# A graph network on one core: GpSimd's loops unrolled, its index copies gone, one addition moved to the Vector engine

### Which function is being tuned?

```python
def _graph_conv(x, src, dst, out_norm_src, in_norm_dst, W, b):
    xn = x * out_norm_src[:, None]
    agg = jax.ops.segment_sum(xn[src], dst, num_segments=N_NODES)
    return (agg * in_norm_dst[:, None]) @ W + b
...
def _transformer_conv(x, src, dst, eattr, Wq, bq, Wk, bk, Wv, bv, We, Ws, bs, H, C, concat):
    q = (x @ Wq + bq).reshape(n, H, C)
    k = (x @ Wk + bk).reshape(n, H, C)
    v = (x @ Wv + bv).reshape(n, H, C)
    e = (eattr @ We).reshape(-1, H, C)
    alpha = jnp.sum(q[dst] * (k[src] + e), axis=-1) / jnp.sqrt(jnp.float32(C))
    m = jax.ops.segment_max(alpha, dst, num_segments=n)
    a = jnp.exp(alpha - m[dst])
    a = a / (jax.ops.segment_sum(a, dst, num_segments=n)[dst] + 1e-16)
    out = jax.ops.segment_sum(a[..., None] * (v[src] + e), dst, num_segments=n)
    out = out.reshape(n, H * C) if concat else jnp.mean(out, axis=1)
    return out + x @ Ws + bs
...
# L0: h = relu(conv(x)); h = relu(conv(h)).   L1: three transformer convolutions with prelu between
x = _layernorm(x + L0(x, src, dst, ...), axis=-1)
x = _layernorm(x + L1(x, edge_attr_32, stack([src, dst]), ...), axis=-1)
```

### What does the change do?

Pool's program is written out: Python loops over the 56 chunks take the place of the hardware loops, every semaphore wait is on a constant, and the indirect DMAs of the five rounds, of phase 0 and of the output take their offsets straight from the index tiles. The copies of index columns, their tiles and semaphores are gone. Phase 0 counts its gathers on a semaphore of its own. The addition of the bias is issued by the Vector engine at the head of its step; in the same step the multiplication of the messages now stands ahead of the layer norm's sum. What is computed is the same.

```diff
--- before.py
+++ after.py
@@ -238,8 +238,6 @@
         gs = [sb(f"gs{b}", [P, T, XW]) for b in range(2)]
         gt = [g[:, :, :].rearrange("p t f -> p (t f)")[:, 0:HC] for g in gs]
-        idxb = [sb(f"idxb{b}", [P, T], I32) for b in range(2)]
-        oidxb = [sb(f"oidxb{b}", [P, T], I32) for b in range(2)]
         hrow = [sb(f"hrow{b}", [P, T, D]) for b in range(2)]
         hd = [sb(f"hd{b}", [P, FS]) for b in range(2)]
         maskF = [sb(f"maskF{b}", [P, FS]) for b in range(2)]
@@ -275,7 +273,7 @@
         mmz, mmd = bank(4), [bank(k) for k in (5, 6, 7)]
@@ -287,7 +285,7 @@
                  "fx_gather fx_scatter "
                  "dve_order pool_order")
         ld = {k: [sem(f"{k}{b}") for b in range(2)] for k in
-              "ld_hrow ld_ea ld_x1 ld_xin gat scat st_xd st_agg st_hn st_hd st_t1 st_t2 st_od".split()}
+              "ld_hrow ld_ea ld_x1 ld_xin got gat scat st_xd st_agg st_hn st_hd st_t1 st_t2 st_od".split()}
         st_x1 = [sem(f"st_x1_{q}") for q in range(4)]
         def settle(eng):
@@ -385,7 +383,7 @@
                     c = 2 * i + b
                     part = bass.ds(c * (NPAD // CH), NPAD // CH)
                     sp.dma_start(ext[part, 0:D], x[part, :]).then_inc(S["ext_stored"], 16)
-                    need(sp, ld["gat"][b], 16 * T * (i + 1))
+                    need(sp, ld["got"][b], 16 * T * (i + 1))
                     sp.dma_start(rows(xd_rows)[:, bass.ds(c * HC, HC)], x1b[b][:, 0:HC]).then_inc(ld["st_xd"][b], 16)
             pairs(sp, PAIRS, xd_body)
@@ -569,25 +567,12 @@
             order(pool.memset(one_t[:, :], 1.0))
             pool.memset(eps_t[:, :], EPS).then_inc(S["pool_consts"], 1)
-            def copy_idx(phase, c, b, idx, before):
-                need(pool, ld["gat"][b], before)
-                pool.tensor_copy(idxb[b][:, :], idx[:, bass.ds(c * T, T)]).then_inc(S["idx_copied"], 1)
-            def gathers(phase, i, b, idx, table, bound, to, width, between=None):
-                c = 2 * i + b
-                base = phase * T * LB
-                need(pool, S["idx_copied"], phase * CH + c + 1)
+            def gathers(phase, c, idx, table, bound, to, width):
                 for t in range(T):
-                    if t == T // 2 and between:
-                        between()
-                    if t == T - 1 and not (isinstance(i, int) and i == PAIRS - 1 and b == 1):
-                        copy_idx(phase, c + 1, 1 - b, idx, base + 16 * T * (i + b))
-                    pool.indirect_dma_start(out=to(b, t)[:, 0:width], out_offset=None, in_=table,
-                                            in_offset=bass.IndirectOffsetOnAxis(ap=idxb[b][:, t:t + 1], axis=0),
-                                            bounds_check=bound, oob_is_err=False).then_inc(ld["gat"][b], 16)
+                    pool.indirect_dma_start(out=to(c % 2, t)[:, 0:width], out_offset=None, in_=table,
+                                            in_offset=bass.IndirectOffsetOnAxis(ap=idx[:, c * T + t:c * T + t + 1], axis=0),
+                                            bounds_check=bound, oob_is_err=False).then_inc(ld["got" if phase == 0 else "gat"][c % 2], 16)
             def opened(r):
@@ -629,14 +614,9 @@
             pool.wait_ge(S["edges_loaded"], 64)
-            copy_idx(0, 0, 0, stage_i[1], 0)
-            def xd_body(i):
-                for b in range(2):
-                    need(pool, ld["st_xd"][b], 16 * i)
-                    gathers(0, i, b, stage_i[1], x, NPAD - 1, lambda b, t: x1b[b][:, t * D:(t + 1) * D], D)
-            pairs(pool, PAIRS, xd_body)
+            for c in range(CH):
+                need(pool, ld["st_xd"][c % 2], 16 * (c // 2))
+                gathers(0, c, stage_i[1], x, NPAD - 1, lambda b, t: x1b[b][:, t * D:(t + 1) * D], D)
             pool.wait_ge(S["ext_stored"], 16 * (CH + 2))
             pool.wait_ge(S["consts_stored"], 16)
@@ -646,26 +626,11 @@
                 idx = stage_i[0] if r == 0 else gi[GI[r]]
                 table, bound, width = (ext, NPAD - 1, XW) if r == 0 else (tab_h1, EPAD + P - 1, D)
-                copy_idx(1 + r, 0, 0, idx, (1 + r) * T * LB)
-                def dense_in(i, b):
-                    need(pool, ld["ld_xin"][b], 16 * (r * PAIRS + i + 1))
-                    need(pool, LS["LA"]["LA_centred"], r * CH + 2 * i + b)
-                    pool.tensor_tensor(yd[0][:, :, :], xin[b][:, :, :], relu_b[1][:, :].unsqueeze(1).broadcast_to([P, T, D]),
-                                       ALU.add).then_inc(S["d_y"], 1)
-                def gc_body(i):
-                    for b in range(2):
-                        first = isinstance(i, int) and i == 0 and b == 0
-                        need(pool, S["gc_msg"], r * CH + 2 * i + b - 1)
-                        gathers(1 + r, i, b, idx, table, bound, lambda b, t: gs[b][:, t, :], width,
-                                None if first else lambda: dense_in(i - 1 + b, 1 - b))
                 if r == 0:
                     pool.wait_ge(S["prepared"], 1)
-                pairs(pool, PAIRS, gc_body)
-                dense_in(PAIRS - 1, 1)
+                for c in range(CH):
+                    need(pool, S["gc_msg"], r * CH + c - 1)
+                    gathers(1 + r, c, idx, table, bound, lambda b, t: gs[b][:, t, :], width)
                 fix(r)
             for l in range(3):
@@ -677,37 +642,23 @@
                     dense_done(pool)
                 opened(r)
                 idx = gi[GI[r]]
-                copy_idx(1 + r, 0, 0, idx, (1 + r) * T * LB)
-                def scatters(i, b):
-                    c = 2 * i + b
-                    need(pool, S["oidx_copied"], c + 1)
-                    need(pool, LS["LE"]["LE_out"], CH + c + 1)
+                def scatters(c):
+                    pool.wait_ge(LS["LE"]["LE_out"], CH + c + 1)
                     for t in range(T):
-                        pool.indirect_dma_start(out=out, out_offset=bass.IndirectOffsetOnAxis(ap=oidxb[b][:, t:t + 1], axis=0),
-                                                in_=hnew[b][:, t, :], in_offset=None, bounds_check=NPAD - 1,
-                                                oob_is_err=False).then_inc(ld["scat"][b], 16)
-                def copy_oidx(i, b):
-                    need(pool, ld["scat"][b], 16 * T * i)
-                    pool.tensor_copy(oidxb[b][:, :], gi[3][:, bass.ds((2 * i + b) * T, T)]).then_inc(S["oidx_copied"], 1)
-                def t_body(i):
-                    for b in range(2):
-                        out_too = l == 2 and not (isinstance(i, int) and i == 0)
-                        if out_too:
-                            copy_oidx(i - 1, b)
-                        need(pool, S["t_trg"], l * CH + 2 * i + b - 1)
-                        gathers(1 + r, i, b, idx, tab[l], NPAD + EPAD - 1, lambda b, t: gt[b][:, t * D:(t + 1) * D], D)
-                        if out_too:
-                            scatters(i - 1, b)
-                pairs(pool, PAIRS, t_body)
+                        pool.indirect_dma_start(out=out, out_offset=bass.IndirectOffsetOnAxis(ap=gi[3][:, c * T + t:c * T + t + 1], axis=0),
+                                                in_=hnew[c % 2][:, t, :], in_offset=None, bounds_check=NPAD - 1,
+                                                oob_is_err=False).then_inc(ld["scat"][c % 2], 16)
+                for c in range(CH):
+                    need(pool, S["t_trg"], l * CH + c - 1)
+                    gathers(1 + r, c, idx, tab[l], NPAD + EPAD - 1, lambda b, t: gt[b][:, t * D:(t + 1) * D], D)
+                    if l == 2 and c >= 2:
+                        scatters(c - 2)
                 if l == 2:
-                    for b in range(2):
-                        copy_oidx(PAIRS - 1, b)
-                        scatters(PAIRS - 1, b)
+                    scatters(CH - 2)
+                    scatters(CH - 1)
                 fix(r)
             pool.wait_ge(S["fx_scatter"], 16 * 5)
@@ -854,7 +805,7 @@
                 for t in range(T):
                     m = pe.transpose(psB[0:D, t * P:(t + 1) * P], slot(hd[b], t + 1), ident[:, :])
                 m.then_inc(S["t_trh"], 1)
-                pe.wait_ge(ld["gat"][b], (3 + l) * T * LB + 16 * T * (i + 1))
+                pe.wait_ge(ld["gat"][b], (2 + l) * T * LB + 16 * T * (i + 1))
                 need(pe, S["t_gT"], n - 1)
                 pair_transposes(psA, lambda t, w: gt[b][:, t * D:(t + w) * D], S["t_trg"])
                 pe.wait_ge(S["t_hdT"], n)
@@ -1435,20 +1386,26 @@
                 cols = bass.ds(c * T, T)
                 la = (LS["LA"], s.n, lnb["lna"], "LA")
                 lb = (LS["LB"], o.n, lnb["lnb"], "LB")
+                if s.dense:
+                    v.wait_ge(ld["ld_xin"][b], 16 * (s.h + 1))
+                    need(v, LS["LA"]["LA_centred"], n - 1)
+                    v.tensor_tensor(yd[0][:, :, :], xin[b][:, :, :], relu_b[1][:, :].unsqueeze(1).broadcast_to([P, T, D]),
+                                    ALU.add).then_inc(S["d_y"], 1)
```

(7 more changed lines are left out.)

### Where does the old version spend its time?

How to read it: one execution, slowest core, us unless ns; L and a number is a source line. 1 busy time by engine, 2 the same in 40 slices (tenths; PEclk the granted TensorE clock), 3 DMA queues, 4 the chain that set the end, 5 groups by cost and what they waited for, 6 DMA issues and landing times.

```text
span 4636.0 us, 74227 instructions
## 1 busy us (share of the span) xinstructions
PE 2920.6 (63%) x14011; PEld 2412.1 (52%) x14011; DVE 3324.1 (72%) x7445; ACT 2219.9 (48%) x7192; POOL 3390.5 (73%) x3295
## 2 busy tenths in 40 slices
PE   7990005888886888878677775777854444444442
PEld 2330004777675677666567774677754444333442
DVE  8995015888886999998677776788875555555554
ACT  6880003655564666666344442444434444444443
POOL 8885477877766676775678775877757778787775
PEclk9995556776775666666566555655555555555555
DMA  3439964555543444444344442444433222222221
GB/s 76 75 73 62 66 100 128 159 154 154 161 154 119 154 151 152 152 152 146 102 126 127 126 126 85 131 132 126 131 96 88 77 73 75 78 78 78 78 78 38
DMA packets 528041, 514.35 MB, mean 111 GB/s; under 512 B 276930, under 2 KB 419057, under 8 KB 527986
## 3 DMA queue, kind: packets, MB, share of 16 engines
q1 hardware_dynamic: 338738, 422.65, 29.6%
q0 software_dynamic: 88720, 89.48, 10.9%
q10 hardware_dynamic: 100528, 1.64, 4.4%
HBM read 218.37 MB, written 324.76 MB: 117 GB/s over the span
## 4 chain that ended last, share of the span: by engine, by line
issue 22%; POOL 22%; PE 9%; DMA 7%; DVE 6%; ACT 2%; POOLq 1%; DVEq 0%; ACTq 0%; SPq 0%
POOL gs L588 16%; DMA gs<-tab,idxb 7%; PE ps L806 5%; POOL out L688 4%; PE ps L798 3%; ACT degrees_or_dense L894 1%; DVE nodes_or_dense L1130 1%; PE ps L803 1%; POOL idxb L576 1%; POOL oidxb L694 1%; PE ps L790 0%; DVE lne_sum L1111 0%; DVE degrees_or_dense L1115 0%; DVE aux_or_rows L1421 0%; POOLq L588 0%
## 5 line engine op out<-in xcount | busy, mean ns | idle before, releaser
L588 POOL DMA_INDIRECT gs<-tab,idxb x1176 | 1311.9, 1116 | 356.1 <-issue 309.1
L806 PEld LDWEIGHTS ps<-wpair,degrees_or_dense 128*128 128x128 f32 (+1 forms) x3584 | 734.1, 269 | 99.0 <-issue 56.9
L806 PE MATMUL ps<-wpair,degrees_or_dense 128*128 128x128 f32 (+1 forms) x3584 | 767.9, 364 | 0.0
L798 PE MATMUL ps<-ident,gs 128*128 128x128 f32 (+1 forms) x672 | 169.0, 401 | 881.5 <-DMA gs<-tab,idxb 881.4
L588 POOL DMA_INDIRECT x1b<-in_x,idxb x392 | 469.3, 1197 | 199.0 <-issue 190.9
L588 POOL DMA_INDIRECT gs<-tab_h,idxb x392 | 453.5, 1157 | 214.7 <-issue 208.0
L798 PEld LDWEIGHTS ps<-ident,gs 128*128 128x128 f32 (+1 forms) x672 | 103.2, 191 | 943.7 <-issue 943.7
L894 ACT ACTIVATE degrees_or_dense<-degrees_or_dense 128x64 f32<-128x64 f32 x1568 | 377.1, 243 | 452.5 <-DVE degrees_or_dense L1115 452.4
L588 POOL DMA_INDIRECT gs<-ext,idxb x392 | 439.0, 1120 | 133.5 <-issue 123.2
L790 PE MATMUL ps<-wkv,kvin 97*128 97x128 f32 x2352 | 523.1, 413 | 0.1
L798 PE MATMUL ps<-ident,nodes_or_dense 128*128 128x128 f32 x1344 | 285.4, 364 | 373.9 <-DVE nodes_or_dense L1130 136.8
(11 more groups left out here) (282 smaller groups left out, 6421.9 us busy)
## 6 DMA issues: line engine op xcount, KB each, us to landing
tab<-nodes_or_dense SPq DMA_DIRECT2D x336, 224.0 KB, 2.7
agg_blk<-aggF SPq DMA_DIRECT2D x280, 256.0 KB
hd_blk<-hd SPq DMA_DIRECT2D x168, 256.0 KB
tab<-aux_or_rows SPq DMA_DIRECT2D x168, 224.0 KB
hrow<-tab SPq DMA_DIRECT2D x168, 224.0 KB
ext<-in_x SPq DMA_DIRECT2D x56, 448.0 KB
xin<-in_x SPq DMA_DIRECT2D x112, 224.0 KB
out<-ehots_or_sums_and_output SPq DMA_DIRECT2D x112, 224.0 KB, 2.0
```

Source lines behind the costliest of these rows:

```text
L588: pool.indirect_dma_start(out=to(b, t)[:, 0:width], out_offset=None, in_=table, in_offset=bass.IndirectOffsetOnAxis(ap=idxb[b][:, t:t + 1] ...
L798: m = pe.transpose(to[0:w * D, t // 2 * P:(t // 2 + 1) * P], tiles(t, w), ident[:, :])
L806: m = pe.matmul(to[:, t * D:t * D + w], lhs[0:w, t // 2 * P:(t // 2 + 1) * P], wpair[k][0:w, 0:w], start=False, stop=t + 2 >= T, skip_grou ...
```

### How fast was the old version?

| | us |
|---|---|
| median of 3 runs | 4650.27 (4636.42 to 4668.57) |
| span of the profiled execution | 4636.0 |
| PE busy | 2920.6 (63%) |
| DVE busy | 3324.1 (72%) |
| ACT busy | 2219.9 (48%) |
| POOL busy | 3390.5 (73%) |
| graph round 0, mostly 760 to 1470 | POOL 533.2, DVE 585.1, PE 580.7 of 710 |
| graph round 1, mostly 1470 to 2240 | POOL 510.0, DVE 704.0, PE 621.8 of 770 |
| transformer rounds 0 and 1, 2240 to 3430 | POOL 904.6, DVE 932.8, PE 885.4 of 1190 |
| transformer round 2, 3500 to 4600 | POOL 867.2, DVE 615.7, PE 463.2 of 1100 |

### What was expected?

Pool was taken to bound most of the kernel, the Vector engine graph round 1. Terms of 40, 45, 45 and 18 us sum to 148 us off 4650, about 4505 us, between 4430 and 4590.

### Faster or slower?

New time over old: 0.9725, so faster.

| | before | after |
|---|---|---|
| median of 4 runs | 4657.32 us | 4520.30 us (4516.47 to 4532.27) |
| ratio after to before | | 0.9725, 95% interval 0.9701 to 0.9749 |
| span of the profiled execution | 4636.0 us | 4516.8 us |
| PE / DVE / ACT / POOL busy | 2920.6 / 3324.1 / 2219.9 / 3390.5 us | 2821.3 / 3251.8 / 2216.9 / 3106.7 us |

A forecast was written before the change was run, and what follows sets the result against it.

The forecast's parts named there:

- Graph round 1: Graph round 1: Pool's addition holds up the Vector engine; 1.35 us a step back against 0.55 us, 0.8 us a step, 45 us.
- Graph round 0: Graph round 0: Pool nearly saturated; 1.4 us leave it, Vector engine and TensorE soon bound; 0.8 us a step, 45 us.
- Preparation: Preparation: phase 0 copies cost up to 0.75 us each while one-hots are made, Pool ends the stage; 18 us gained.
- Transformer rounds: Transformer rounds and output: removed index copies give 22 us over 168 steps, output's copies 27 us over 56; together 40 us.
- The risk that was named: Written-out program: fetching over 3,000 indirect DMAs adds 1 us in 280 steps, near 4780 us; slower by over 1% at 0.05.

### Why the forecast of the sum held, and where a term of it missed

The forecast was 4505 us from four terms, 148 us in all; the kernel took 4520.3 us. That is 2.75% less by the measured ratio (about 128 us), 137 us by the medians and 119 us by the two traces. By the traces the terms were 18, 45, 45 and 40 us as forecast and 19, 41, 39 and 19 us as measured. A stage is taken here from its first gather on Pool to that of the next.

**The main cause** of the gain, about half of it, is that Pool's addition of the bias held up the Vector engine in the two graph rounds. Moving this addition to the Vector engine, with loops and copies left in, took 64 us off (ratio 0.9862); putting it back on Pool in the changed kernel gave back 1.7%, about 78 us, of which the traces show 64 us in the two graph rounds. The forecast read the hold-up from two means that were out of line with their neighbours: a scan of 1.96 us that took 1.23 us where no addition ran beside it, and a normalisation of 1.23 us beside an equal operation of 0.63 us. After, they are 1.22 and 0.63 us, and the addition itself costs the Vector engine 0.62 us. An addition on Pool that nobody uses made the scan 2.50 us long and graph round 1 41 us longer, while an eighth gather on Pool, 1.27 us a step, made that round no longer at all (764.4 us both times). So in this round it was neither Pool's time nor the wait for its result. The timeline of the kernel before says the same step by step: 53 of the round's 56 additions stretched one operation of the Vector engine with two inputs in SBUF, by 74 us in all, and the moved addition costs 35 us, which leaves the 39 us that were measured. The second cause is the index copies: put back into the changed kernel they cost 61 us by the ratios and 46 us by the traces, nearly all outside the graph rounds.

The Trainium skill, on its page "SBUF — State Buffer", section "Who interferes with whom", says that a Vector instruction with two inputs in SBUF and a GpSimd instruction that reads SBUF contend, that what they share is an exclusive lock, and that the order of issue decides which of them is blocked. By that rule, the trace agrees on who contends and for how long: the scan, which reads two tiles, ended 1.10 us after the end of Pool's addition, about the 1.22 us of a free scan; with the unused addition it ended 1.09 us after it (1508.72 + 1.14 = 1509.86 and 1508.23 + 2.72 = 1510.95 us). The order can't be read from the starts in the trace: in the 28 steps of graph round 1 in which the scan was held up, its record begins 0.21 to 0.65 us ahead of the addition's. In the two steps in which it began 0.75 and 0.97 us ahead it kept its length, and there the addition took 1.39 and 1.17 us in place of 1.14.

**Graph round 1**: forecast 45 us, measured 39.3. The balance of a step was forecast as 1.35 us given back (the two means make it 1.33) less 0.55 for the addition, 0.80 us; the stage gave 0.70. The two lengths came as forecast (0.74 and 0.60 us shorter), but the addition took 0.62 us. The waits for ScalarE changed as well: that of the sum of squares grew from 5.1 to 36.5 us in the round, that of an operation that reads a matmul's result fell from 22.4 to 9.5 us.

**Graph round 0**: forecast 45 us, measured 41.4, and the reason was half right. The forecast took Pool, nearly without a gap there, as the bound. An eighth gather in each step, 80 us of Pool's time, brought back 16 us. The unused addition took some 92 us of Pool's time there (1.15 us and a wait of 0.79 us for its end in place of a gap of 0.30 us, 56 times) and brought back 51 us. So Pool's time counted, and the hold-up of the Vector engine counted more. It was also smaller here than in round 1: in the kernel before, 47 of the 56 additions stretched an operation of the Vector engine, by 54 us in all, less 35 us for the moved addition. Moving the addition alone gave 23.5 us of the 41.4; the rest of this round belongs to the written-out program without copies, and what in it was left unsettled. The copies put back cost only 4.2 us there, and two kernels that differ in the hardware loops alone were 13.7 us apart in it, in one trace each.

**Preparation**: forecast 18 us, from copies of up to 0.75 us in the gathers of this stage (one took 0.93 us, the 57 together 27.6 us); measured 19.3 us, and 19 us for the copies put back. The stage varied by 10.6 us between four kernels with the same program in it, so that a match to 1 us is luck.

**Transformer rounds**: this is the term that was mis-sized. Forecast 40 us for the copies that go, measured 19.2 us in the pair of traces (4.9, 2.7 and 11.6 us by rounds) and 27 us with the copies put back. The forecast subtracted what each copy took and left the gathers as they were. They didn't stay so. In the last transformer round the copies had taken 53.3 us (35.2 for the output, 18.1 for the gathers), and the gain was 11.6 us. The group of its gathers, before, from 3477 to 4602 us:

```profile
L588 POOL DMA_INDIRECT gs<-tab,idxb x392 | 418.7, 1068 | 104.7 <-issue 95.0 <-POOL oidxb L694 8.3 <-POOL idxb L576 1.3
...
L694 POOL COPY oidxb<-gi 128x7 int32 (+1 forms) x56 | 35.2, 628 | 0.0
L576 POOL COPY idxb<-gi 128x7 int32 (+1 forms) x55 | 18.1, 330 | 0.2
```

After, from 3370 to 4483 us:

```profile
L573 POOL DMA_INDIRECT gs<-tab,gi x392 | 445.0, 1135 | 121.2 <-issue 118.9 <-DMA tab<-frow,fixi 2.1 <-PE ps L749 0.3
```

Each gather is 67 ns longer, 26.3 us over 392, and the gaps before them grew by 16.5 us, since a copy had stood in some of them; 53.3 less 26.3 less 16.5 leaves 10.5 us, close to the 11.6 us by which the round fell. With the copies put back the gathers were again at 1070 ns. A copy of seven integers that takes 628 ns, where others took 190, seems to be mostly a wait inside an instruction, which a later gather has when the copy is gone. The places in the chunk bear this out in part: the seventh gather, behind the place of the index copy, grew from 1.02 to 1.23 us, but the first, behind that of the output's copy, only from 1.27 to 1.29 us, while the second and the fifth grew by 0.19 and 0.16 us and the sixth fell by 0.09 us. All of the growth is in the gathers that have an instruction of the Vector engine beside them (1.10 us before, 1.18 us after); the hundred or so of the round without one took 1.00 us both times. That points at a wait for the Vector engine; no run shows it by a change.

**The risk that was named**, that the written-out indirect DMAs (2,744 of the chunks, not over 3,000) stall on being fetched, didn't come: the stalls of about 3 us stayed as they were, while the profile's instruction queue carried 0.61 MB in place of 0.31. In the timeline of the transformer rounds they stand before gathers at these places, before and then after:

```profile
3026.97 0.99 POOL L588 DMA_INDIRECT gs<-tab,idxb  x1 [2.82 <-issue]
```

```profile
3084.06 0.99 POOL L573 DMA_INDIRECT gs<-tab,gi  x1 [2.91 <-issue]
```

In the second transformer round they are 163.4 and 163.6 us apart before, 163.2 and 162.5 us after. That they come from fetching is not shown. The loops themselves cost nothing that could be told from zero in the whole: two kernels that differ in them alone stood at 0.9857 and 0.9862 of the kernel before.

### What carries over to other kernels?

Look for an instruction whose mean length is out of line with its equals on the same engine, and put the timeline of GpSimd beside it: a small addition there, in a place where GpSimd has time to spare, cost the Vector engine more (1.34 us a step in graph round 1) than doing the addition itself (0.62 us). Before the time of a removed instruction is counted as gain, ask whether its length is work or a wait; here half of what the last round's copies took came back as longer gathers. And of several edits made together, ask what each one bears: here the moved addition and the missing copies gave about 64 and 61 us, and the unrolling, which was most of the diff, gave nothing over the whole that could be told apart from zero.

### What did the runs show of the hardware that was not expected?

A strip of one column in a wide index tile serves an indirect DMA as well as a small tile: the median gather from the first table took 0.997 us with the offsets read in place, and 0.999 to 1.017 us in the three kernels with copied ones. An indirect DMA kept its distance of 0.30 us to the one before it, in hardware loops with register waits and in straight code with constants alike. And straight code had no more stalls of the 3 us kind than loops: six of 2.6 to 3.8 us in the first two transformer rounds both ways, 162 to 169 us apart within a round.

An operation of the Vector engine that ran beside Pool's addition ended at a fixed distance behind it, wherever the two had begun: 1.09 to 1.10 us for the 28 scans that were held up in graph round 1 before, 0.48 to 0.49 us for the 20 normalisations, whose free lengths are 1.22 and 0.62 us.
